# The last two batches of an attention and spiking feed-forward kernel: the second product of batch 14 moved between the two halves of the last batch, with count buffers of the last batch's own

## The chip, the cores and the metric

The kernel runs on one core of a Trainium2 chip. Its engines are TensorE (PE, matrix products; its weight loads are shown as PEld), VectorE (DVE), ScalarE (ACT), GpSimd (POOL), and SyncE (SP), which only issues transfers here. They run at the same time and are ordered by semaphores that the kernel writes out by hand. The metric is the device time of one execution in microseconds (us), and the median over runs is used.

## The reference

The input is 16 batches of 256 tokens with 128 features. For each batch:

```python
x = x + layernorm(attention(layernorm(x)))       # 16 heads, exp features, linear attention
x = x + layernorm(ffn(layernorm(x)))
```

The part that this change touches is the feed-forward half:

```python
h = square(relu(x @ W_fc.T))                     # 128 -> 512
y = h @ W_proj.T                                 # 512 -> 128
for _ in range(5):                               # leaky membrane with reset
    reset = (mem > 1)
    mem = 0.9 * mem + y - reset
    spikes += (mem > 1)
out = x + layernorm(spikes / 5)
```

With a constant `y`, the number of spikes in five steps depends on `y` alone, so the kernel counts how many of five fixed thresholds `y` exceeds. It leaves out the division by 5, which the layer norm removes when its epsilon is scaled by 25.

## The kernel before

A batch passes through about a dozen stages, and the kernel is a software pipeline over batches: each engine has its own hand-written list of stages, in which step `t` of a loop works on different stages of up to nine batches (`for t in range(STEPS)`). Nothing reorders the lists: an engine runs its instructions in the order in which they are written, and a wait stops all that stands behind it on that engine. Most buffers are doubled and picked by the parity of the batch.

After the loop stands a tail, again written out by hand, for the batches that are still in the pipeline. `LAST` is batch 15. In the tail, batch 15 is worked on in two halves `h` of 128 tokens each (functions whose names begin with `last_`, with PSUM banks from `tail_bank`), while batches 12 to 14 still go as whole batches of 256 tokens. The stages at the end of each batch are:

- PE, first feed-forward product: `ffn_in(b)` (L996), `last_ffn_in(h)` (L1038).
- ACT, relu and square of it: `rectify` (L670) and `square` (L677), `last_rectify_square(h)` (L705 and L708). The result is `hsq`.
- PE, second product: `ffn_out(b)` (L1009), `last_ffn_out(h)` (L1045).
- ACT, scaling of the product to `y_sb`: `scale_y(b)` (L686), `last_scale_y(h)` (L715).
- DVE, counting: `count_spikes(b)` is one comparison (L1262) and four instructions that compare and add (L1265), which alternate between two buffers `cnt`; `last_count(h)` does so for 128 tokens (L1330, L1333). Then come the statistics of the counts (L1163 and L1171; L1303 and L1308), which give mean and variance in `mv`.
- POOL: reciprocal standard deviation `rstd` from the variance (`power`, L427 and L429; `last_power`, L500 and L502), and the negated mean `nmean` (L454; L515).
- the output, `(cnt - mean) * rstd + x1`: for batches 0 to 13 on POOL (`output`, L462 and L467), for batch 14 on DVE (`output`, L1281 and L1285) and for the halves of batch 15 on DVE (`last_output(h)`, L1344 and L1347). `cn` is the one buffer between its two steps. SP then stores `xo`.

At the end of the tail DVE's list is: count batch 13 and its statistics, the same for batch 14, `last_count(0)`, `last_count(1)`, output of batch 14, `last_output(0)`, `last_output(1)`. POOL's list is: output of batch 12, `last_inverse_var_x1` for both halves, `rstd` and `nmean` and output of batch 13, `rstd` and `nmean` of batch 14, then `rstd` and `nmean` of each half of batch 15. The counts of batch 15 use the buffers `cnt[1]`, which those of batch 13 used; so `last_count` begins with `wait(dve, s_cn, 2 * (b - 1))`, a wait until POOL has read batch 13's counts (L462).

Of the kernel before, what the change touches and what calls it, by code (L numbers as in the profile page):

```python
# [8 lines left out]
ALU = mybir.AluOpType  # L9
# [3 lines left out]
P = 128  # L13
EPS_LN = 1e-5
EPS_FAVOR = 1e-6
BETA = 0.9
NUM_STEPS = 5
# [60 lines left out]
def sandwich_kernel(nc, x, front, bias, masks, rest, indicator, out, HD, M):  # L78
    NB, N, D = x.shape
    H = D // HD  # L80
    FF = 512
    NT = N // P
# [17 lines left out]
    with ExitStack() as ctx:  # L100
        def sb(name, shape, dt=F32):
            return ctx.enter_context(nc.sbuf_tensor(name, shape, dt))

        def two(name, shape, dt=F32):
            return [sb(f"{name}{i}", shape, dt) for i in range(2)]
# [87 lines left out]
        hsq = two("hsq", [P, FC, N])  # L193
        y_sb = two("y_sb", [P, NT * D])
        cnt = [two(f"cnt{i}_", [P, NT * D]) for i in range(2)]
        cn = sb("cn", [P, NT, D])
        xo = two("xo", [P, NT, D])

# [207 lines left out]
        def _(pool):  # L406
# [44 lines left out]
            @batch  # L451
            def rstd_spikes(b):
                power(3, b, EPS_LN * NUM_STEPS * NUM_STEPS, neg_half)
                pool.tensor_scalar(nmean[b % 2][:, :], mv[3][b % 2][:, :, 0], -1.0, None, ALU.mult).then_inc(s_nmean, 1)  # L454
# [57 lines left out]

            def last_rstd_spikes(h):
                last_power(3, h, EPS_LN * NUM_STEPS * NUM_STEPS, neg_half)
                pool.tensor_scalar(nmean[LAST % 2][:, h:h + 1], mv[3][LAST % 2][:, h:h + 1, 0], -1.0, None,  # L515
                                   ALU.mult).then_inc(s_nmean, 1)

            for t in range(STEPS):
                inverse_var_x1(t - 5)
# [14 lines left out]
                last_inverse_var_x1(h)  # L534
            rstd_spikes(LAST - 2)
            output(LAST - 2)
            rstd_spikes(LAST - 1)
            for h in range(NT):
                last_rstd_spikes(h)

# [1 line left out]
        def _(act):  # L542
# [136 lines left out]
            @batch  # L679
            def scale_y(b):  # L680
                p = b % 2
                act.wait_ge(s_y, b + 1)
                act.wait_ge(s_rstd[2], b + 1)
                wait(act, s_cnt, NUM_STEPS * upto(b - 1))
                for t in range(NT):
                    act.activation(y_sb[p][:, t * D:(t + 1) * D], one_bank(Y, b)[:, t * D:(t + 1) * D], ACT.Copy,  # L686
                                   scale=rstd[2][p][:, t:t + 1]).then_inc(s_ysb, 1)
# [67 lines left out]
            for h in range(NT):  # L755
                last_x1_t(h)
            square(LAST - 1)
            for h in range(NT):
                last_rectify_square(h)
            scale_y(LAST - 1)  # L760
            for h in range(NT):
                last_scale_y(h)

        @block.tensor
        def _(pe):
# [343 lines left out]
            keep_busy(2)  # L1109
            for h in range(NT):  # L1110
                last_x1_transpose(h)
            for h in range(NT):
                last_ffn_in(h)
            ffn_out(LAST - 1)
            for h in range(NT):
                last_ffn_out(h)

        @block.vector
        def _(dve):
# [154 lines left out]
            def output(b):  # L1274
                p = b % 2
                dve.wait_ge(s_rstd[3], b + 1)
                dve.wait_ge(s_nmean, b + 1)
                wait(dve, s_xo, b)
                wait(dve, s_store[p], 16 * (b // 2))
                for t in range(NT):  # L1280
                    dve.tensor_scalar(cn[:, t, :], cnt[p][0][:, t * D:(t + 1) * D], nmean[p][:, t:t + 1],  # L1281
                                      rstd[3][p][:, t:t + 1], ALU.add, ALU.mult).then_inc(s_cn, 1)
                dve.wait_ge(s_cn, 2 * (b + 1))
                dve.wait_ge(s_x1, 2 * (b + 1))
                dve.tensor_tensor(xo[p][:, :, :], cn[:, :, :], x1[b % N1][:, :, :], ALU.add).then_inc(s_xo, 1)  # L1285
# [37 lines left out]

            def last_count(h):
                b = LAST
                c = [a[:, h * D:(h + 1) * D] for a in cnt[b % 2]]
                y = y_sb[b % 2][:, h * D:(h + 1) * D]
                dve.wait_ge(s_ysb, 2 * b + h + 1)
                wait(dve, s_cn, 2 * (b - 1))
                dve.tensor_scalar(c[0], y, thresholds[0], None, ALU.is_gt).then_inc(s_cnt, 1)  # L1330
                for n in range(1, NUM_STEPS):
                    dve.wait_ge(s_cnt, NUM_STEPS * (b + h) + n)
                    dve.scalar_tensor_tensor(c[n % 2], y, thresholds[n], c[(n - 1) % 2], ALU.is_gt,  # L1333
                                             ALU.add).then_inc(s_cnt, 1)
                dve.wait_ge(s_cnt, NUM_STEPS * (b + h + 1))
                last_stats(3, h, c[0])

            def last_output(h):
                b, p = LAST, LAST % 2
                dve.wait_ge(s_rstd[3], b + h + 1)  # L1340
                dve.wait_ge(s_nmean, b + h + 1)
                wait(dve, s_xo, b)
                wait(dve, s_store[p], 16 * (b // 2))
                dve.tensor_scalar(cn[:, h, :], cnt[p][0][:, h * D:(h + 1) * D], nmean[LAST % 2][:, h:h + 1],  # L1344
                                  rstd[3][p][:, h:h + 1], ALU.add, ALU.mult).then_inc(s_cn, 1)
                dve.wait_ge(s_cn, 2 * b + h + 1)
                dve.tensor_tensor(xo[p][:, h, :], cn[:, h, :], x1[b % N1][:, h, :], ALU.add).then_inc(s_last, 1)  # L1347

# [107 lines left out]
```

## Time and profile before

| | us |
|---|---|
| median of 3 runs | 246.03 (245.01 to 246.08) |
| the profiled execution's own time | 244.46 |
| its span, from first to last instruction | 242.6 |
| PE busy | 220.4 (91%) |
| DVE busy | 198.7 (82%) |
| ACT busy | 177.1 (73%) |
| POOL busy | 141.7 (58%) |

A profile shows one execution. Busy shares are averages over the whole span. The change touches only the last 18 us of it, so the timeline of those, engine by engine, is what is read here: a row has a start, a duration, and in brackets how long the engine had been idle and what ended that. A row can stand for several instructions (x4) that follow each other; the time from one row to the next is what a chain costs.

### The profile page before, as it was taken

The page shows a single profiled execution, that of the slowest core. Times are in us where ns is not written, and L with a number is a line of the kernel's source. Part 1 is how long each engine was busy: PE and PEld are TensorE (multiplying, and loading weights), DVE is VectorE, ACT ScalarE, POOL GpSimd, SP SyncE. Part 2 cuts the span into 40 slices and gives each one's busy share as a digit, 9 for nine tenths or more (in the row PEclk, how much of TensorE's full clock was granted, in tenths as well). Part 3 has the DMA queues.
Part 4 walks back from the last instruction along what each step waited for, and adds up shares of the span by engine and source line. Part 5 has one row for each costly group of instructions (what it writes and reads, how often), then busy time and mean ns, then how long its engine had stood idle before and what let it go on. Part 6 is the DMA issues. An engine that isn't in the chain of part 4 may idle for free.

```text
span 242.6 us, 7528 instructions
## 1 busy us (share of the span) xinstructions
PE 220.4 (91%) x2524; PEld 160.9 (66%) x2524; DVE 198.7 (82%) x588; ACT 177.1 (73%) x349; POOL 141.7 (58%) x436
## 2 busy tenths in 40 slices
PE   8889879899999999999999999999999999989900
PEld 2544637577777777776777777777778776766900
DVE  3437877777798999998998989898989898966785
ACT  3544767697979797978788797979797867783800
POOL 7405152716158676675757575757585675664872
PEclk9999988999999999999999999999999999999995
DMA  6265221223031223223141414141422120000001
GB/s 156 98 195 176 64 93 45 87 68 107 26 108 53 81 69 89 92 67 110 43 132 43 135 47 130 46 130 46 132 69 89 45 66 24 0 26 3 22 22 43
DMA packets 23302, 18.67 MB, mean 77 GB/s; under 512 B 2145, under 2 KB 22754, under 8 KB 23266
## 3 DMA queue, kind: packets, MB, share of 16 engines
q1 hardware_dynamic: 23122, 17.81, 23.9%
q8 instruction: 21, 0.34, 0.6%
q10 hardware_dynamic: 144, 0.39, 0.6%
q14 instruction: 15, 0.12, 0.2%
HBM read 11.90 MB, written 6.29 MB: 75 GB/s over the span
## 4 chain that ended last, share of the span: by engine, by line
PE 68%; DVE 9%; issue 7%; POOL 6%; DMA 4%; ACT 3%; SPq 1%; POOLq 0%; DVEq 0%
PE wide L996 10%; PE wide L1009 7%; PE wide L920 7%; PE wide L826 7%; PE wide L802 6%; PE wide L942 5%; PE wide L875 3%; PE wide L976 3%; PE wide L906 3%; DMA stack<-parts_dram 3%; PE wide L814 3%; PE wide L882 3%; PE wide L955 2%; DVE nmax_k L1187 2%; PE wide L930 2%
## 5 line engine op out<-in xcount | busy, mean ns | idle before, releaser
L1187 DVE TENSOR_REDUCE nmax_q<-wide 128x16 f32<-128x1024 f32 x32 | 38.9, 1219 | 14.6 <-PE wide L826 14.6
L427 POOL TENSOR_SCALAR var<-mv 128x2 f32<-128x2 f32 x61 | 13.4, 220 | 50.1 <-issue 34.6
L1187 DVE TENSOR_REDUCE nmax_k<-wide 128x16 f32<-128x1024 f32 x32 | 37.7, 1219 | 3.8 <-PE wide L826 3.4
L429 POOL TENSOR_TENSOR rstd<-var,neg_half 128x2 f32<-128x2 f32 x46 | 32.9, 715 | 3.8
L626 ACT ACTIVATE eq_t<-wide 128x1024 f32<-128x1024 f32 x32 | 30.8, 1012 | 3.4 <-PE wide L882 3.2
L634 ACT ACTIVATE ek<-wide 128x1024 f32<-128x1024 f32 x32 | 31.0, 1021 | 0.6 <-PE wide L906 0.6
L1009 PEld LDWEIGHTS wide<-cst,hsq 128*128 128x128 f32 x240 | 28.8, 192 | 1.8 <-ACT hsq L677 1.3
L1009 PE MATMUL wide<-cst,hsq 128*128 128x128 f32 x240 | 29.5, 276 | 0.0
L996 PE MATMUL wide<-x_t,wfc_t 128*128 128x256 f32 x120 | 29.4, 388 | 0.0
L1265 DVE SCALAR_TENSOR_TENSOR cnt<-y_sb,cnt 128x256 f32<-128x256 f32 x60 | 25.9, 431 | 2.1
L996 PEld LDWEIGHTS wide<-x_t,wfc_t 128*128 128x128 f32 x120 | 21.6, 189 | 8.6 <-ACT x_t L665 6.3
L826 PE MATMUL wide<-pst,stack 64*128 64x128 f16 x512 | 22.7, 219 | 1.9 <-DMA stack<-parts_dram 1.2
L618 ACT ACTIVATE parts_kt<-wide 128x128 bf16<-128x128 bf16 x32 | 7.7, 275 | 19.4 <-PE wide L896 19.4
L826 PEld LDWEIGHTS wide<-pst,stack 64*128 64x128 f16 x512 | 15.1, 94 | 9.6 <-issue 5.5
L670 ACT ACTIVATE relu<-wide 128x1024 f32<-128x1024 f32 x15 | 15.4, 1024 | 5.4 <-PE wide L996 5.4
L1171 DVE BATCH_NORM_AGGREGATE mv<-st 128x2 f32<-128x6 f32 x122 | 17.7, 177 | 1.1 <-DVE st L1163 0.7
L575 ACT ACTIVATE xn<-xin,shift,rstd 128x128 f32<-128x128 f32 x32 | 14.0, 487 | 6.2 <-POOL shift L439 6.2
L920 PE MATMUL wide<-ek,vaug 128*32 128x129 f32 x512 | 18.3, 285 | 0.2 <-ACT ek L634 0.2
L802 PE MATMUL wide<-xn_t,wqk_t 128*128 128x256 f32 x64 | 18.0, 404 | 0.3
L942 PE MATMUL wide<-eq_t,kvb 128*32 128x256 f32 x256 | 17.1, 385 | 0.8 <-ACT kvb L642 0.8
L473 POOL CAST parts_k<-nmax_k 128x16 bf16<-128x16 f32 x32 | 6.3, 198 | 19.5 <-DVE nmax_k L1187 18.3
L802 PEld LDWEIGHTS wide<-xn_t,wqk_t 128*128 128x128 f32 x64 | 10.8, 189 | 7.5 <-issue 6.0
(145 smaller groups left out, 500.6 us busy)
## 6 DMA issues: line engine op xcount, KB each, us to landing
stack<-parts_dram SPq DMA_DIRECT2D x64, 128.0 KB, 2.6
xin<-in_x_dram SPq DMA_DIRECT2D x16, 128.0 KB, 2.1
parts_dram<-hi SPq DMA_DIRECT2D x16, 128.0 KB, 2.4
parts_dram<-lo SPq DMA_DIRECT2D x16, 128.0 KB, 2.2
out_dram<-xo SPq DMA_DIRECT2D x15, 128.0 KB, 2.3
cst<-in_rest_dram ACTq DMA_DIRECT2D x1, 384.0 KB, 3.8
cst<-in_front_dram SPq DMA_DIRECT2D x1, 320.0 KB, 3.1
ind<-in_indicator_dram SPq DMA_DIRECT2D x1, 256.0 KB, 3.3
```

The costliest lines, as they stand in the source:

```text
L429: pool.tensor_tensor(rstd[k][p][:, :], var[k][:, :], exponent[:, :], ALU.pow).then_inc(s_rstd[k], 1)
L626: act.activation(eq_t[b % 2][:, :, :].rearrange("p (e h i) n -> p e h (i n)", e=NE, h=2)[:, :, j, :], two_banks((FT0, FT1)[j], b).rearrang ...
L634: act.activation(ek[b % 2][:, t, :, 0:2 * M], two_banks((FK0, FK1)[t], b).rearrange("p (n c) -> p n c", n=NP), ACT.Exp, scale=EXP_SCALE).t ...
L802: mm = pe.matmul(one_bank(QK, b)[:, j * N:(j + 1) * N], wqk_t[:, j, :], xn_t[b % 2][:, :], start=True, stop=True)
L826: mm = pe.matmul(w[:, c:c + 2 * M], stack[p][64 * e:64 * (e + 1), i, j, t * P:(t + 1) * P], pst[64 * e:64 * (e + 1), :], start=(i == 0), s ...
L920: mm = pe.matmul(one_bank(KV, b)[c * PW:(c + 1) * PW, r * MW:(r + 1) * MW], vaug[p][:, t * NP + n, :], ek[p][:, t, n, :], start=(t == 0 an ...
L942: mm = pe.matmul(one_bank(OUT, b)[c * PW:(c + 1) * PW, r * N:(r + 1) * N], kvb[p][:, n, :], eq_t[p][:, n, :], start=(r == 0), stop=True, t ...
L996: mm = pe.matmul(two_banks(FF1, b)[:, c * N:(c + 1) * N], wfc_t[:, c, :], x1_t[b % 2][:, :], start=True, stop=True)
L1009: mm = pe.matmul(one_bank(Y, b)[:, t * D:(t + 1) * D], hsq[b % 2][:, c, t * P:(t + 1) * P], wpr_t[:, c, :], start=(c == 0), stop=(c == FC ...
L1171: dve.bn_aggr(mv[k][p][:, t, :], st[k][:, t, :]).then_inc(s_mv[k], 1)
L1187: dve.tensor_reduce(nm[:, t, :], w.rearrange("p (h m) -> p h m", h=H), AX_X, ALU.max, negate=True).then_inc(s_done[t], 1)
L1265: dve.scalar_tensor_tensor(c[n % 2][:, :], y, thresholds[n], c[(n - 1) % 2][:, :], ALU.is_gt, ALU.add).then_inc(s_cnt, 1)
```

## The change

Three things are changed, all in the tail. On PE and ACT, batch 14's second product and its scaling are moved in between the two halves of batch 15's first product and its relu and square. The counts of batch 15 get two buffers `cnt_last` of their own, and the wait for batch 13's output goes. On DVE, the outputs of batches 14 and 15 subtract the mean in `mv` instead of adding `nmean`, so that POOL no longer computes `nmean` for these and DVE doesn't wait for it.

```diff
+        cnt_last = two("cnt_last", [P, NT * D])
...
             def last_rstd_spikes(h):
                 last_power(3, h, EPS_LN * NUM_STEPS * NUM_STEPS, neg_half)
-                pool.tensor_scalar(nmean[LAST % 2][:, h:h + 1], mv[3][LAST % 2][:, h:h + 1, 0], -1.0, None,
-                                   ALU.mult).then_inc(s_nmean, 1)
...
             output(LAST - 2)
-            rstd_spikes(LAST - 1)
+            power(3, LAST - 1, EPS_LN * NUM_STEPS * NUM_STEPS, neg_half)
...
             square(LAST - 1)
-            for h in range(NT):
-                last_rectify_square(h)
+            last_rectify_square(0)
             scale_y(LAST - 1)
+            last_rectify_square(1)
...
-            for h in range(NT):
-                last_ffn_in(h)
+            last_ffn_in(0)
             ffn_out(LAST - 1)
+            last_ffn_in(1)
...
             def output(b):
                 dve.wait_ge(s_rstd[3], b + 1)
-                dve.wait_ge(s_nmean, b + 1)
...
-                    dve.tensor_scalar(cn[:, t, :], cnt[p][0][:, t * D:(t + 1) * D], nmean[p][:, t:t + 1],
-                                      rstd[3][p][:, t:t + 1], ALU.add, ALU.mult).then_inc(s_cn, 1)
+                    dve.tensor_scalar(cn[:, t, :], cnt[p][0][:, t * D:(t + 1) * D], mv[3][p][:, t, 0:1],
+                                      rstd[3][p][:, t:t + 1], ALU.subtract, ALU.mult).then_inc(s_cn, 1)
...
             def last_count(h):
-                c = [a[:, h * D:(h + 1) * D] for a in cnt[b % 2]]
+                c = [a[:, h * D:(h + 1) * D] for a in cnt_last]
                 dve.wait_ge(s_ysb, 2 * b + h + 1)
-                wait(dve, s_cn, 2 * (b - 1))
...
             def last_output(h):
-                dve.wait_ge(s_nmean, b + h + 1)
...
-                dve.tensor_scalar(cn[:, h, :], cnt[p][0][:, h * D:(h + 1) * D], nmean[LAST % 2][:, h:h + 1],
-                                  rstd[3][p][:, h:h + 1], ALU.add, ALU.mult).then_inc(s_cn, 1)
+                dve.tensor_scalar(cn[:, h, :], cnt_last[0][:, h * D:(h + 1) * D], mv[3][p][:, h, 0:1],
+                                  rstd[3][p][:, h:h + 1], ALU.subtract, ALU.mult).then_inc(s_cn, 1)
```

On PE, the last products of the program before; `x_t` is batch 15's transposed input, and of the two `hsq` rows L1009 is batch 14 and L1045 is batch 15:

```order
L1038 MATMUL wide<-x_t,wfc_t 128x128 [waits s_x1t_sb]
L1038 MATMUL wide<-x_t,wfc_t 128x128 x3
L1038 MATMUL wide<-x_t,wfc_t 128x128 [waits s_x1t_sb]
L1038 MATMUL wide<-x_t,wfc_t 128x128 x3
L1009 MATMUL wide<-cst,hsq 128x128 [waits s_relu,s_hsq]
L1009 MATMUL wide<-cst,hsq 128x128 x7
```

The same place on PE after the change, where the lines have moved up by one:

```order
L1037 MATMUL wide<-x_t,wfc_t 128x128 [waits s_x1t_sb]
L1037 MATMUL wide<-x_t,wfc_t 128x128 x3
L1008 MATMUL wide<-cst,hsq 128x128 [waits s_relu,s_hsq]
L1008 MATMUL wide<-cst,hsq 128x128 x7
L1037 MATMUL wide<-x_t,wfc_t 128x128 [waits s_x1t_sb]
L1037 MATMUL wide<-x_t,wfc_t 128x128 x3
```

Batch 14's eight products now stand ahead of the second half's four. What follows (L1045, both halves) stands where it stood.

On ACT, the same place before; `y_sb0` is batch 14, `wide1` the halves of batch 15:

```order
L677 ACTIVATE hsq0<-relu 128x1024 [waits s_y,s_relu]
L705 ACTIVATE relu<-wide1 128x4x128 [waits s_y,s_hsq,s_ff1]
L708 ACTIVATE hsq1<-relu 128x4x128 [waits s_relu]
L705 ACTIVATE relu<-wide1 128x4x128 [waits s_ff1]
L708 ACTIVATE hsq1<-relu 128x4x128 [waits s_relu]
L686 ACTIVATE y_sb0<-wide0,rstd2_0 128x128 [waits s_cnt,s_rstd2,s_y]
L686 ACTIVATE y_sb0<-wide0,rstd2_0 128x128
```

And after the change:

```order
L676 ACTIVATE hsq0<-relu 128x1024 [waits s_y,s_relu]
L704 ACTIVATE relu<-wide1 128x4x128 [waits s_y,s_hsq,s_ff1]
L707 ACTIVATE hsq1<-relu 128x4x128 [waits s_relu]
L685 ACTIVATE y_sb0<-wide0,rstd2_0 128x128 [waits s_cnt,s_rstd2,s_y]
L685 ACTIVATE y_sb0<-wide0,rstd2_0 128x128
L704 ACTIVATE relu<-wide1 128x4x128 [waits s_ff1]
L707 ACTIVATE hsq1<-relu 128x4x128 [waits s_relu]
```

The scaling of batch 14 now stands ahead of the relu and square of the second half.

## Rows read from the trace of the kernel before

**Rows 1.** The chain that ended last: start us, duration us, what.

```profile
232.46 0.46 POOL cn L462
...
239.98 0.29 DVE xo L1347
```

**Rows 2.** Timeline of DVE, the tail: start us, duration us, then as said above.

```profile
225.43 2.07 DVE L1265 SCALAR_TENSOR_TENSOR cnt<-y_sb,cnt 128x256 f32<-128x256 f32 x4
...
229.63 0.30 DVE L1262 TENSOR_SCALAR cnt<-y_sb 128x256 f32<-128x256 f32 x1 [1.39 <-ACT y_sb L686]
229.96 1.81 DVE L1265 SCALAR_TENSOR_TENSOR cnt<-y_sb,cnt 128x256 f32<-128x256 f32 x4
...
232.22 0.28 DVE L1171 BATCH_NORM_AGGREGATE mv<-st 128x2 f32<-128x6 f32 x2
233.02 0.78 DVE L1330 TENSOR_SCALAR cnt<-y_sb 128x128 f32<-128x128 f32 x1 [0.52 <-POOL cn L462]
...
235.60 0.18 DVE L1308 BATCH_NORM_AGGREGATE mv<-st 128x2 f32<-128x6 f32 x1
235.70 0.19 DVE L1330 TENSOR_SCALAR cnt<-y_sb 128x128 f32<-128x128 f32 x1
...
238.38 0.43 DVE L1285 TENSOR_TENSOR xo<-cn,x 128x256 f32<-128x256 f32 x1
239.01 0.35 DVE L1344 TENSOR_SCALAR cn<-cnt,nmean,rstd 128x128 f32<-128x128 f32 x1 [0.21 <-POOL nmean L515]
```

**Rows 3.** Timeline of POOL, the end of its list.

```profile
231.50 0.35 POOL L454 TENSOR_SCALAR nmean<-mv 128x2 f32<-128x2 f32 x1
232.03 0.88 POOL L462 TENSOR_SCALAR cn<-cnt,nmean,rstd 128x128 f32<-128x128 f32 x2 [0.18 <-POOL nmean L454]
232.99 0.72 POOL L467 TENSOR_TENSOR xo<-cn,x 128x256 f32<-128x256 f32 x1
...
234.12 0.71 POOL L429 TENSOR_TENSOR rstd<-var,neg_half 128x2 f32<-128x2 f32 x1
...
238.21 0.57 POOL L502 TENSOR_TENSOR rstd<-var,neg_half 128x1 f32<-128x1 f32 x1
```

**Rows 4.** Timeline of PE and of ACT where the products are moved.

```profile
225.09 2.05 PE L1038 MATMUL wide<-x_t,wfc_t 128*128 128x128 f32 x16
226.98 1.95 PE L1009 MATMUL wide<-cst,hsq 128*128 128x128 f32 x16
...
225.26 1.05 ACT L677 ACTIVATE hsq<-relu 128x1024 f32<-128x1024 f32 x1
...
227.55 0.58 ACT L705 ACTIVATE relu<-wide 128x512 f32<-128x512 f32 x1
228.16 0.63 ACT L708 ACTIVATE hsq<-relu 128x512 f32<-128x512 f32 x1
228.97 0.63 ACT L686 ACTIVATE y_sb<-wide,rstd 128x128 f32<-128x128 f32 x2 [0.18 <-PE wide L1009]
...
230.76 0.37 ACT L715 ACTIVATE y_sb<-wide,rstd 128x128 f32<-128x128 f32 x1 [0.53 <-PE wide L1045]
```

**Rows 5.** Shortest, median and longest (ns) of L1265 and L462, 205 us on.

```profile
L1265 DVE SCALAR_TENSOR_TENSOR cnt<-y_sb,cnt x16: 424/426/560, 208.0 to 231.3; 128x256 f32<-128x256 f32 x16
...
L462 POOL TENSOR_SCALAR cn<-cnt,nmean,rstd x6: 449/450/605, 213.7 to 232.5; 128x128 f32<-128x128 f32 x6
```

**Rows 6.** Stretches: busy us of PE, PEld, DVE, ACT, POOL, granted clock, DMA share, GB/s.

```profile
31.00:34.60 3.60, 2.16 (x13) 0.91 (x11) 2.98 (x8) 1.99 (x6) 2.32 (x11) 1.00 0.36 118
34.60:38.00 3.40, 3.26 (x44) 2.14 (x44) 1.86 (x5) 2.76 (x6) 1.32 (x4) 0.50 0.03 7
...
216.00:222.00 6.00, 5.16 (x47) 3.99 (x48) 4.88 (x20) 3.63 (x10) 1.90 (x4) 1.00 0.08 22
```

**Rows 7.** Timeline of PE: one kind of product in two places.

```profile
36.20 1.95 PE L920 MATMUL wide<-ek,vaug 128*32 128x129 f32 x32
...
212.29 1.09 PE L920 MATMUL wide<-ek,vaug 128*32 128x129 f32 x32
```

## The prediction

> **What bounds the kernel now.** The page says that PE is busy 91% of the time, but the change leaves the first 225 us alone, so I read only the tail: first the chain that ended last, then the timelines of DVE, POOL, PE and ACT.
>
> The chain's end is DVE work: the last `xo` ends at 239.98 + 0.29 = 240.27 [rows 1], and what follows is the last stores, the same before and after. Backwards from there DVE runs without a hole worth naming down to 233.02, where `last_count(0)` starts. There DVE had waited 0.52 us for POOL's `cn` of batch 13 [rows 2], which ends at 232.46 + 0.46 = 232.92 [rows 1]. Before that DVE counts batch 14 from 229.63, and for that it had waited 1.39 us for ACT's `y_sb` [rows 2]. So two waits stand on the path of DVE, and the rest of the tail is DVE at work. A third loss hides in a duration: the comparison L1330 takes 0.78 us at 233.02, but 0.19 us at 235.70, on the same shape [rows 2]. At 233.02 POOL's `xo` is running, from 232.99 to 233.71 [rows 3], and the comparison ends at 233.80, just behind it.
>
> **The move of batch 14's product.** L1009 starts at 226.98, right behind the 16 matmul passes of L1038. Its input `hsq` is ready at 225.26 + 1.05 = 226.31 [rows 4]. With one half of L1038 (8 passes, half of the 1.89 us between the two starts, so until 226.04) ahead of it, `ffn_out(14)` waits for `hsq` and starts at 226.31 plus a semaphore of about 0.05, 226.36. Starting cold it takes as long as L1038, 2.05 us, and not the 1.95 of a start in the stream [rows 4]: it ends at 228.41. ACT starts `y_sb` 0.04 after the end (before: 228.93 to 228.97), so at 228.45 instead of 228.97, and ACT is free for it, since relu and square of the first half end some 0.4 us ahead of that, where those of the second half did not yet begin. Gain at DVE's first count of batch 14: **0.52 us** (229.63 to 229.11). Bounds: 0.62 if the cold start costs nothing, 0.4 if the semaphore takes twice as long. Nothing else hides it, since DVE is idle until then.
>
> What the move delays: the second half's first product now runs from about 228.25 to 229.31; relu 0.58 and square 0.63 with their gaps [rows 4] end near 230.60. ACT's list has `y_sb` of the first half behind that: it ends near 231.06, where before it ended at 230.23. `ffn_out` of the second half ends near 231.81, its `y_sb` near 232.22 instead of 230.76 + 0.37 = 231.13 [rows 4]. DVE needs them at 231.90 and 234.4 (below). Both are covered, the first by 0.84 us and the second by over 2 us.
>
> **The wait for batch 13's output.** Counting batch 14 and its statistics takes as long as before; the last aggregates start at 232.22 and 232.32 and end at 232.50 [rows 2]. The next comparison can start 0.10 behind the start of an aggregate (235.60 to 235.70 [rows 2]), so at 232.42 by the old clock instead of 233.02: **0.60 us**. By the new one it is 231.90.
>
> **The comparison that stood behind POOL's xo.** At 231.90 that `xo` is far off, so the comparison takes 0.19 instead of 0.78: **0.59 us**, if it isn't blocked by something else.
>
> **What takes its place.** POOL is not made earlier: `nmean` of batch 13 ends at 231.85, `cn` runs from 232.03 to 232.91, `xo` from 232.99 to 233.71 [rows 3]. Before, DVE sat idle beside `cn`. Now the whole of `last_count(0)` runs beside `cn`, `cn` and `xo`. The nearest row is the count of batch 13: its four instructions at 225.43 took 2.07 us, with POOL's output of batch 12 beside them, against 1.81 for the same four at 229.96 [rows 2]; the longest single one is 560 ns against a median of 426 [rows 5], so 0.13 for each that fell beside a `cn`. In `last_count(0)` about three of the four fall beside `cn` or `xo`: 3 x 0.13 = 0.40 us, **a cost of 0.40**. Lower bound 0.13 (only one is hit, the pieces are half as long). Upper bound: the comparison starts just behind `cn` and waits out one of its instructions, 0.45 [rows 5], which makes 0.85. It starts at 231.90 by my sum and `cn` at about 232.0, so the order of the two is close to even; I take the nearest row, 0.40, and keep 0.85 in the range. POOL is slowed too, by perhaps 0.25 (a `cn` took up to 605 ns against 450 [rows 5]), so it has `rstd` of batch 14 near 235.1 instead of 234.83 [rows 3]. DVE's output of batch 14 asks for it only at 236.5.
>
> The Trainium skill, in SBUF — State Buffer, section "Who interferes with whom", has it that VectorE and GpSimd share one pair of SBUF ports under an exclusive lock, taken by a `tensor_scalar` in its fast mode or an instruction with two SBUF inputs, and that whichever starts first keeps it for the whole instruction while the other stands still. The 0.78 us comparison agrees with that; the 560 ns instructions don't, since a full block by a 450 ns `cn` would cost far more than 0.13. By the page's rule the sum would be that of the second rival below.
>
> **The means.** On POOL three instructions go (0.24 us each or so), all off the path: POOL's `rstd` of the second half ends at 238.21 + 0.57 = 238.78 [rows 3], ahead even of `last_output(0)` at 239.01 [rows 2], and as both hang on DVE's counts they move together and the margin stays. What DVE gains is one semaphore less ahead of `last_output(0)`: the 0.21 us between 238.81 and 239.01 [rows 2] is a chain of waits that had all been met, apart from DVE's own `xo`. I take **0.08 us** off it; bounds 0 and 0.2. `cn` with a subtraction has the same shape and the same two scalar operands, so no change.
>
> **The sum**: 0.52 + 0.60 + 0.59 + 0.08 - 0.40 = 1.39 us. DVE's own times then are: comparison of `last_count(0)` 231.90, of `last_count(1)` 234.4 (2.09 clean plus 0.40), output of batch 14 at 236.4, last `xo` ending near 238.9. The profiled execution took 244.46 at a span of 242.6; it would take 243.07. The runs shown have a median 1.57 us above that execution, so on the median's scale it is 246.03 - 1.39 = **244.6 us**. Its own range: 0.4 + 0.60 + 0.59 + 0 - 0.85 = 0.74 at the low end and 0.62 + 0.60 + 0.59 + 0.2 - 0.13 = 1.88 at the high end, 244.15 to 245.3.
>
> **The rivals.**
>
> *The block moves, but the move of the product doesn't pay.* The 0.52 is absent because `ffn_out(14)` isn't earlier at DVE: it was held by `hsq` in any case, or PE's queue has the loads in such an order that they wait. Against it: `hsq` is ready 0.67 us ahead of the product's start [rows 4]. Then 1.39 - 0.52 = 0.87, 245.2 us. Here the change doesn't fully do what it says. Chance 0.13.
>
> *POOL keeps DVE out until it is done.* The comparison at 231.90 loses to `cn`, as it lost to `xo` before, and isn't let in between the instructions that follow; or each of the four that follow is held for a whole POOL instruction. In place of the wait for POOL's `cn` stands a block by `cn`, `cn` and `xo`, and `last_count(0)` is again at 233.8 behind its comparison. All that is left is the 0.08: 246.03 - 0.08 = 245.95 us. For it: the one time that a comparison met a big POOL instruction it was held for 0.59 us, right to its end [rows 2, 3]. Against it: 2.07 against 1.81 [rows 2]. This is what the page's rule gives. Chance 0.18.
>
> *TensorE's clock falls in the new holes* (the slower side). PE now stands still from 226.15 to 226.36 and again near 230.4. If the granted clock fell at the first, from 1.00 to 0.50, that is from 2.4 to 1.2 GHz, products would take 1.95 / 1.09 = 1.8 times as long [rows 7]: `ffn_out(14)` would last 3.5 us, `y_sb` would come 1.0 us later than before, and the second half of batch 15, behind it in both lists, near 235.7. DVE would then start batch 14 at 230.6, `last_count(0)` at 233.4, and its last `xo` would end near 240.55: 0.3 us slower, 246.3. It decides from where `y_sb` of batch 14 is more than 1.2 us late. For it: the clock did fall once, at 34.6 us, after a stretch with PE busy 2.16 of 3.60 us [rows 6]. Against it: at 216 to 222 PE was busy 5.16 of 6.00 us and stayed at 1.00 [rows 6], and the new tail is as dense as that. Chance 0.04.
>
> **How the numbers follow.** The forecast has 0.65, the rivals 0.13, 0.18 and 0.04. What can be told from no change is 0.5%, 1.23 us, and the forecast of 1.39 lies just beyond that. Of the forecast's 0.65 about 0.47 lies beyond (0.52 with what a lucky median adds), of the rivals next to nothing: faster 0.52. Within: 0.44. Slower: 0.04, from the clock and from the scatter of the runs (245.01 to 246.08). The range takes the forecast's own, reaches up to the second rival, and down by some of that scatter: 243.8 to 246.0.
>
> **What would show each step.** L1008 starts at 226.4 by the old clock with a wait for `hsq`, and DVE's wait before batch 14's first comparison shrinks from 1.39 to about 0.87. There is no wait before `last_count(0)`, and its comparison takes 0.19. The four that follow it are longer than the 0.29 of the second half, by 0.40 together; if the comparison shows 0.6 or more, the lock decides. DVE has no wait for `y_sb` of batch 15 nor for `rstd`, and PE's clock stays at 1.00 until after the last product. I am wrong if DVE shows a wait behind 231.9, or if the sum from its first comparison of batch 14 to its last `xo` (10.64 us before) isn't near 9.8.

## The result, and the profile after

| | before | after |
|---|---|---|
| median, 22 runs each | 244.84 us (242.63 to 247.83) | 242.82 us (240.94 to 244.70) |
| ratio | | 0.9933, 95% interval 0.9906 to 0.9959 |
| profiled execution: time, span | 244.46, 242.6 us | 242.35, 240.4 us |

The change makes the kernel faster by 0.67% (0.41 to 0.94%), 1.65 us of 244.84, with 1.00 to 2.30 us in the interval; the two medians in the table differ by 2.02 us. The ratio, here and in the experiments, leaves out runs in a slower state, those more than 1.5% above the fastest run of their kernel (three before and one after here). The forecast of the gain, 1.39 us, is inside the interval. The forecast of the time is not right: 242.82 lies below the range of 243.8 to 246.0.

DVE's timeline in the changed kernel, from its count of batch 14 to the end (start us, duration us, instruction, idle time before it):

```profile
228.94 0.29 DVE L1261 TENSOR_SCALAR cnt<-y_sb 128x256 f32<-128x256 f32 x1 [0.87 <-ACT y_sb L685]
229.27 1.81 DVE L1264 SCALAR_TENSOR_TENSOR cnt<-y_sb,cnt 128x256 f32<-128x256 f32 x4
...
231.73 0.19 DVE L1327 TENSOR_SCALAR cnt_last<-y_sb 128x128 f32<-128x128 f32 x1
231.96 1.41 DVE L1330 SCALAR_TENSOR_TENSOR cnt_last<-y_sb,cnt_last 128x128 f32<-128x128 f32 x4
...
233.93 0.19 DVE L1327 TENSOR_SCALAR cnt_last<-y_sb 128x128 f32<-128x128 f32 x1
234.16 1.28 DVE L1330 SCALAR_TENSOR_TENSOR cnt_last<-y_sb,cnt_last 128x128 f32<-128x128 f32 x4
...
235.91 0.60 DVE L1279 TENSOR_SCALAR cn<-cnt,mv,rstd 128x128 f32<-128x128 f32 x2
236.55 0.43 DVE L1283 TENSOR_TENSOR xo<-cn,x 128x256 f32<-128x256 f32 x1
237.07 0.34 DVE L1340 TENSOR_SCALAR cn<-cnt_last,mv,rstd 128x128 f32<-128x128 f32 x1
...
238.03 0.29 DVE L1343 TENSOR_TENSOR xo<-cn,x 128x128 f32<-128x128 f32 x1
```

The wait before batch 14's count is 0.87 where it was 1.39, the wait before `last_count(0)` is gone, and its comparison takes 0.19 where it took 0.78 [rows 2]. No wait is left from 228.94 on.

PE and ACT where the products are moved, the same kernel:

```profile
224.92 1.16 PE L1037 MATMUL wide<-x_t,wfc_t 128*128 128x128 f32 x8
226.20 2.05 PE L1008 MATMUL wide<-cst,hsq 128*128 128x128 f32 x16
228.08 1.06 PE L1037 MATMUL wide<-x_t,wfc_t 128*128 128x128 f32 x8
...
228.28 0.63 ACT L685 ACTIVATE y_sb<-wide,rstd 128x128 f32<-128x128 f32 x2 [0.80 <-PE wide L1008]
```

The cold start of L1008 takes the 2.05 us that were forecast, and everything here is 0.17 us early, as the whole of this execution is: L1037 starts at 224.92, L1038 did at 225.09 [rows 4]. To be rid of such shifts, I measure each kernel's **tail** below as one stretch: from the start of the first half's product of batch 15 to the end of the last `xo`. Before it is 225.09 to 240.27, 15.18 us; after, 224.92 to 238.32, **13.40 us**. That is a gain of 1.78 us in the tail.

POOL, the same kernel, from `rstd` of batch 13 on:

```profile
230.79 0.86 POOL L430 TENSOR_TENSOR rstd<-var,neg_half 128x2 f32<-128x2 f32 x1
...
232.19 1.04 POOL L463 TENSOR_SCALAR cn<-cnt,nmean,rstd 128x128 f32<-128x128 f32 x2 [0.18 <-POOL nmean L455]
233.32 0.72 POOL L468 TENSOR_TENSOR xo<-cn,x 128x256 f32<-128x256 f32 x1
...
236.76 0.69 POOL L503 TENSOR_TENSOR rstd<-var,neg_half 128x1 f32<-128x1 f32 x1
```

It is 0.16 us later with `cn` than before [rows 3] although this execution is 0.17 us early, and its last `rstd` ends at 237.45, 0.2 us before DVE's `last_output(1)` starts at 237.66. DVE doesn't wait for POOL yet, but POOL is the next bound.

### The profile page after: what moved, and what is told of

It is laid out like the page before. It is cut to its first block and busy times, and to the rows that moved or that the text cites. A ratio compares the mean times of both kernels' runs of the same rounds, so it can differ in the third digit from the quotient of the medians.

```text
span 240.4 us, 7518 instructions
## 1 busy us (share of the span) xinstructions
PE 220.0 (92%) x2521; PEld 160.5 (67%) x2524; DVE 198.1 (82%) x588; ACT 177.0 (74%) x349; POOL 141.9 (59%) x433
## 5 line engine op out<-in xcount | busy, mean ns | idle before, releaser
L1186 DVE TENSOR_REDUCE nmax_q<-wide 128x16 f32<-128x1024 f32 x32 | 38.9, 1219 | 14.6 <-PE wide L825 14.5
L1008 PEld LDWEIGHTS wide<-cst,hsq 128*128 128x128 f32 x240 | 28.8, 192 | 2.1 <-ACT hsq L676 1.6
L1008 PE MATMUL wide<-cst,hsq 128*128 128x128 f32 x240 | 29.6, 276 | 0.1
L574 ACT ACTIVATE xn<-xin,shift,rstd 128x128 f32<-128x128 f32 x32 | 14.1, 490 | 6.6 <-POOL shift L440 6.6
L919 PE MATMUL wide<-ek,vaug 128*32 128x129 f32 x512 | 17.4, 276 | 0.6 <-ACT ek L633 0.6
```

The source lines that it names most:

```text
L919: mm = pe.matmul(one_bank(KV, b)[c * PW:(c + 1) * PW, r * MW:(r + 1) * MW], vaug[p][:, t * NP + n, :], ek[p][:, t, n, :], start=(t == 0 an ...
L1008: mm = pe.matmul(one_bank(Y, b)[:, t * D:(t + 1) * D], hsq[b % 2][:, c, t * P:(t + 1) * P], wpr_t[:, c, :], start=(c == 0), stop=(c == FC ...
L1186: dve.tensor_reduce(nm[:, t, :], w.rearrange("p (h m) -> p h m", h=H), AX_X, ALU.max, negate=True).then_inc(s_done[t], 1)
```

## The experiments

### The kernel before against itself

Nothing is edited.

> The kernel before, unchanged, against itself. What failed in the forecast is the step from the profiled execution to the median: 246.03 was the median of three runs, and 22 runs have 244.84. Theory: single executions of one kernel scatter by more than the gain (242.6 to 247.8 so far), so a median of three or five is off by up to 1 us or so: the ratio's interval holds 1.000, and the medians of the two sides differ by up to 1 us, with neither at 246.0. Rival: the level is steady within a session and the change gained more than the 1.4 us worked out, up to 3 us: then the two sides agree within 0.3 us and lie near 246. In the profile the stretch from the start of L1038 to the end of the last xo is 15.18 us again by either theory, if the tail is steady within 0.05 us.

Measured: 244.44 us median of 12 against 245.31 for the 35 runs of the same kernel beside it, ratio 0.9985 (0.9945 to 1.0025); tail 15.16 us. Single runs lie between 242.7 and 247.4 us, but for one of 712.34 us, whose cause is not known. Taken three by three in their order, those beside it have medians from 243.3 to 246.1 us. A median of three is thus uncertain by more than the change is worth, and the level of 246.03 that the forecast started from was such a median. The theory holds, and the steady level of the rival falls. Its other half, that the change gained more than 1.39 us, isn't settled here; the tail settles it below.

### Only the order

```diff
-            for h in range(NT):
-                last_ffn_in(h)
+            last_ffn_in(0)
             ffn_out(LAST - 1)
+            last_ffn_in(1)
...
-            for h in range(NT):
-                last_rectify_square(h)
+            last_rectify_square(0)
             scale_y(LAST - 1)
+            last_rectify_square(1)
```

> Only the move of batch 14's product and of its scaling; batch 15's counts still use batch 13's buffers, and the means are added as before. Theory: the waits stand in series, so DVE's count of batch 14 starts 0.52 us earlier, but last_count(0) waits for POOL's cn of batch 13 as before, and POOL is not earlier (in the changed kernel it is 0.3 us later, since the count of batch 14 now runs beside its rstd). The stretch from the start of L1038's first half to the end of the last xo is 15.2 to 15.5 us (15.18 before), the time unchanged or up to 0.3 us longer. Rival: the move is worth its 0.52 by itself: 14.66.

Measured: ratio 1.0017 (0.9970 to 1.0063), tail 15.44 us, 0.26 longer than before. DVE's timeline in it:

```profile
229.58 0.29 DVE L1262 TENSOR_SCALAR cnt<-y_sb 128x256 f32<-128x256 f32 x1 [0.86 <-ACT y_sb L686]
...
233.77 0.78 DVE L1330 TENSOR_SCALAR cnt<-y_sb 128x128 f32<-128x128 f32 x1 [1.32 <-POOL cn L462]
```

The wait for `y_sb` shrinks by 0.53 and the wait for POOL's `cn` grows from 0.52 to 1.32, so the gain is given back in the next wait and 0.26 more with it. POOL reaches its `cn` 0.27 us later after the start of the tail than before (7.21 us, before 6.94). Two of its rows beside the count of batch 14 have grown, the `rstd` to 0.72 us and the `var` to 0.50:

```profile
230.03 0.72 POOL L502 TENSOR_TENSOR rstd<-var,neg_one 128x1 f32<-128x1 f32 x1
230.83 0.50 POOL L427 TENSOR_SCALAR var<-mv 128x2 f32<-128x2 f32 x1
```

Before, the same two took:

```profile
229.52 0.55 POOL L502 TENSOR_TENSOR rstd<-var,neg_one 128x1 f32<-128x1 f32 x1
230.16 0.31 POOL L427 TENSOR_SCALAR var<-mv 128x2 f32<-128x2 f32 x1
```

So POOL is slowed as the count of batch 14 moves against it. Alone, the move is worth nothing. One of the 12 runs took 524.51 us, and its cause is not known.

### Only the count buffers

```diff
+        cnt_last = two("cnt_last", [P, NT * D])
...
-                c = [a[:, h * D:(h + 1) * D] for a in cnt[b % 2]]
+                c = [a[:, h * D:(h + 1) * D] for a in cnt_last]
-                wait(dve, s_cn, 2 * (b - 1))
```

> Only the count buffers of batch 15's own, without the wait for batch 13's output; products in the old order, means added. Theory: the wait of 0.60 us goes, and the comparison no longer stands behind POOL's xo (0.59), but at 232.4 by the old clock it meets POOL's cn (232.03 to 232.91), and by what the comparison behind xo shows it is held for up to 0.45 us. The stretch is 15.18 - 1.19 + 0.1 to 0.6, so 14.1 to 14.6 us. Rival (POOL keeps DVE out until cn, cn and xo are done): 15.1. Rival (no hold by cn, 0.13 for the four that follow as in the changed kernel): 14.1.

Measured: ratio 0.9968 (0.9935 to 1.0000), tail 14.58 us: 0.60 less, at the far end of what was expected (14.1 to 14.6), but what is held is another instruction. Both rivals, 15.1 and 14.1, fall. DVE and POOL in it, then the first two of DVE's four adds by themselves:

```profile
233.30 0.19 DVE L1330 TENSOR_SCALAR cnt_last<-y_sb 128x128 f32<-128x128 f32 x1
233.53 1.89 DVE L1333 SCALAR_TENSOR_TENSOR cnt_last<-y_sb,cnt_last 128x128 f32<-128x128 f32 x4
...
232.91 0.90 POOL L463 TENSOR_SCALAR cn<-cnt,nmean,rstd 128x128 f32<-128x128 f32 x2 [0.18 <-POOL nmean L455]
233.89 0.72 POOL L468 TENSOR_TENSOR xo<-cn,x 128x256 f32<-128x256 f32 x1
...
233.53 0.42 DVE L1333 SCALAR_TENSOR_TENSOR cnt_last<-y_sb,cnt_last 128x128 f32<-128x128 f32 x1
233.98 0.78 DVE L1333 SCALAR_TENSOR_TENSOR cnt_last<-y_sb,cnt_last 128x128 f32<-128x128 f32 x1
```

The comparison is not held although `cn` runs (0.19 at 233.30). The four adds take 1.89 instead of 1.27. The first, beside the second `cn`, takes 0.42 instead of 0.29. The second starts 0.09 us behind the start of POOL's `xo` and takes 0.78, as long as the comparison did in the kernel before, which started 0.02 behind it. So of the 1.19 us, 0.6 is lost again to being held. One of the 12 runs took 311.47 us, and its cause is not known.

### Order and buffers together

Both edits above, the means still added.

> Order and buffers together, means added as before. Theory: all but what the means bring, so the stretch is the changed kernel's 13.40 plus about 0.1: 13.5 us, that is 1.68 below before. Rival: the means matter by the three instructions that leave POOL, which is busy without a hole from 228 on; then rstd and nmean of batch 15's second half come late for last_output(1), and the stretch is 13.7 to 14.0.

Measured: ratio 0.9928 (0.9890 to 0.9966), tail 13.87 us. The rival won: the means are worth 0.46 us of the tail on top of the other two, not 0.1. The ratios of the times (0.9928, and 0.9933 for the changed kernel) can't tell the two apart. Its last rows on POOL and DVE:

```profile
238.37 0.57 POOL L503 TENSOR_TENSOR rstd<-var,neg_half 128x1 f32<-128x1 f32 x1
238.91 0.26 POOL L516 TENSOR_SCALAR nmean<-mv 128x1 f32<-128x1 f32 x1
...
239.28 0.35 DVE L1344 TENSOR_SCALAR cn<-cnt_last,nmean,rstd 128x128 f32<-128x128 f32 x1 [0.19 <-POOL nmean L516]
```

Here DVE waits 0.19 us for `nmean` of the last half, which POOL, with no gap above 0.2 us since batch 12, has at 239.17. With the waits gone from DVE's list, POOL is at the end of the path.

### Only the means

```diff
             def last_rstd_spikes(h):
                 last_power(3, h, EPS_LN * NUM_STEPS * NUM_STEPS, neg_half)
-                pool.tensor_scalar(nmean[LAST % 2][:, h:h + 1], mv[3][LAST % 2][:, h:h + 1, 0], -1.0, None,
-                                   ALU.mult).then_inc(s_nmean, 1)
...
-            rstd_spikes(LAST - 1)
+            power(3, LAST - 1, EPS_LN * NUM_STEPS * NUM_STEPS, neg_half)
...
-                dve.wait_ge(s_nmean, b + 1)
```

and `ALU.subtract` of `mv` in both of DVE's output functions, as in the change.

> Only the means: subtracted from mv on DVE, the three nmean instructions on POOL gone; order and count buffers as before. Theory: POOL is ahead of DVE here by the wait for batch 13's output, so the stretch is 15.18 - 0.1: 15.05 to 15.1 us. Rival (they are worth the 0.46 us here too by which the changed kernel, 13.41, is ahead of order and buffers alone, 13.87): 14.7.

Measured in one execution of 244.00 us: tail 14.96 us, 0.22 less than before. That is twice what the theory said (0.1) and half of what the rival said (0.48); neither holds. `last_output(0)` follows 0.52 us behind the start of batch 14's `xo` where it took 0.63 before (238.38 to 239.01 [rows 2]):

```profile
238.20 0.43 DVE L1282 TENSOR_TENSOR xo<-cn,x 128x256 f32<-128x256 f32 x1
238.72 0.35 DVE L1340 TENSOR_SCALAR cn<-cnt,mv,rstd 128x128 f32<-128x128 f32 x1
```

That is 0.11. Another 0.07 lies between the last statistics and the output of batch 14 (0.18 before, 237.56 to 237.74; 0.11 here, 237.45 to 237.56), and 0.03 in the adds beside which POOL's `nmean` ran (1.31 to 1.28).

### The changed kernel again

> The changed kernel, unchanged, a second time. In the profiled execution its stretch from the start of the first half's product of batch 15 to the end of the last xo was 13.41 us against 15.18. Theory: the tail is steady and the scatter of the times is made in the first 20 us (in the first five executions profiled after the first, batch 0's second product started anywhere from 55.7 to 57.0 us, and from there each kernel kept step), so the stretch is 13.41 within 0.05 and the ratio near 0.993, its interval reaching some 0.4% to both sides. Rival: the tail itself varies, and the stretch is off by 0.3 or more.

Measured: 242.45 us median of 12, ratio 0.9925 (0.9888 to 0.9962); tail 13.39 us. The tail agrees within 0.02 us; the rival falls.

### The count made to meet POOL's output

The changed kernel with one wait more, so that the count of batch 15 begins while POOL is in its second `cn`:

```diff
             def last_count(h):
                 dve.wait_ge(s_ysb, 2 * b + h + 1)
+                wait(dve, s_cn, 2 * (b - 2) + 1)
                 dve.tensor_scalar(c[0], y, thresholds[0], None, ALU.is_gt).then_inc(s_cnt, 1)
```

> The changed kernel, but last_count(0) begins only when POOL has finished the first of its two cn instructions of batch 13, so that DVE's comparison falls into the second, and what follows into POOL's xo. The question is how a DVE instruction fares that starts while POOL is in one. Theory A (held to the end of that one POOL instruction and done 0.08 to 0.14 us after it, as the comparison and an add met by xo were): comparison 0.45 to 0.5 us, the first add about 0.8, the next three 0.29: stretch about 15.2 us, all of the gain gone by 0.8 us of delay. Theory B (the comparison, with one input, isn't held by cn, adds are): comparison 0.19, stretch 14.9. Theory C (slowed in proportion only, by 0.13 each): 14.5.

Measured in one execution of 244.12 us: tail 14.72 us. DVE and POOL, and the first two of DVE's adds by themselves:

```profile
233.16 0.23 DVE L1328 TENSOR_SCALAR cnt_last<-y_sb 128x128 f32<-128x128 f32 x1 [0.89 <-POOL cn L463]
233.42 1.72 DVE L1331 SCALAR_TENSOR_TENSOR cnt_last<-y_sb,cnt_last 128x128 f32<-128x128 f32 x4
...
232.60 0.93 POOL L463 TENSOR_SCALAR cn<-cnt,nmean,rstd 128x128 f32<-128x128 f32 x2 [0.18 <-POOL nmean L455]
233.62 0.72 POOL L468 TENSOR_TENSOR xo<-cn,x 128x256 f32<-128x256 f32 x1
...
233.42 0.29 DVE L1331 SCALAR_TENSOR_TENSOR cnt_last<-y_sb,cnt_last 128x128 f32<-128x128 f32 x1
233.74 0.75 DVE L1331 SCALAR_TENSOR_TENSOR cnt_last<-y_sb,cnt_last 128x128 f32<-128x128 f32 x1
```

By the total, B (14.9) and C (14.5) are about as near and A (15.2) misses; the rows decide. The comparison starts at 233.16 inside the second `cn` (until 233.53) and takes 0.23, so it is hardly held, against A. The add at 233.74, 0.12 us behind the start of `xo`, takes 0.75 instead of 0.29, against C. B is nearest, but it had adds held by `cn` too, and the first add, which starts at 233.42 while `cn` runs, takes 0.29. The meeting with `xo` costs 0.46 us. This tail is 1.32 us longer than the changed kernel's: the comparison starts 0.97 later, of which 0.89 is the wait, and takes 0.04 longer, and the four adds take 1.72 instead of 1.41.

### POOL's output of batch 13 cut short

```diff
+                w = 2 if b == LAST - 2 else D
...
-                    pool.tensor_scalar(cn[:, t, :], cnt[p][0][:, t * D:(t + 1) * D], nmean[p][:, t:t + 1],
+                    pool.tensor_scalar(cn[:, t, 0:w], cnt[p][0][:, t * D:t * D + w], nmean[p][:, t:t + 1],
...
-                pool.tensor_tensor(xo[p][:, :, :], cn[:, :, :], x1[b % N1][:, :, :], ALU.add)
+                pool.tensor_tensor(xo[p][:, :, 0:w], cn[:, :, 0:w], x1[b % N1][:, :, 0:w], ALU.add)
```

> The changed kernel, with POOL's output of batch 13 cut to two columns of each half (the rest of that batch's output is left out), so that nothing big runs on POOL beside last_count(0). Theory: DVE loses only 0.13 us to it in the changed kernel, at its fourth add, so the stretch is 13.26 against 13.40. Rival: the two engines slow each other in more places, and it is 13.0 or less.

This version leaves out all but two columns of each half of batch 13's output. Measured in one execution of 242.13 us: tail 13.29 us (237.81 + 0.29 less 224.81), 0.11 less than the changed kernel. The theory (13.26) comes near and the rival falls: what the edit takes away cost DVE about 0.1 us in the changed kernel.

```profile
231.84 1.31 DVE L1331 SCALAR_TENSOR_TENSOR cnt_last<-y_sb,cnt_last 128x128 f32<-128x128 f32 x4
...
232.07 0.88 POOL L464 TENSOR_SCALAR cn<-cnt,nmean,rstd 128x2 f32<-128x2 f32 x2 [0.18 <-POOL nmean L455]
233.04 0.21 POOL L469 TENSOR_TENSOR xo<-cn,x 128x4 f32<-128x4 f32 x1
```

POOL's `xo` falls from 0.72 to 0.21 us, but its two `cn` take 0.88 us for 2 columns, as they do for 128 in the kernel before. So `cn` still runs beside the count here, and only its reading of the data is shorter.

### The warm-up left out

The kernel before without the eight products on idle data at its start:

```diff
             wait(pe, s_warm, 1)
-            keep_busy(8)
             wait(pe, s_brow, 16)
```

> The kernel before without its first eight warm-up products (on idle data, at 1.2 us); tail as before. In nine executions profiled the scatter of the level arose ahead of 58 us: the products of L778 took 0.91 us for two where the granted clock was at full speed by then and 1.65 where not, and the first lo came at 9.1 to 11.4 us; from batch 0's second product to the last ones it was 169.1 us each time. Theory: the clock rises only some time after PE has become busy, and that moment decides the level; without the warm-up the first lo starts at 12 us or later in every execution, and the time is 1 to 3 us longer, with the tail's stretch 15.16. Rival: the moment doesn't hang on what PE does, and the first lo comes at 9 to 11.4 us with the time unchanged, since the eight products lie ahead of the first data.

Measured: 245.80 us median of 12, ratio 1.0048 (1.0010 to 1.0086); tail 15.16. The time is longer, by 1.2 us at the middle of the interval, but in the one execution profiled the first `lo` (an intermediate of batch 0 that DVE writes) came at 10.4 us, not at 12 or later. Neither text has both right. The warm-up is worth about 1 us on average, and what decides where in 9 to 11.4 us the first `lo` falls is open.

### A version that goes on

Batches 13 and 14 get `(cnt - mean) * rstd` on ACT, POOL adds `x1` for batch 13 behind the `rstd` of batch 14, and DVE puts out the first half of batch 15 ahead of batch 14. The edit is against the changed kernel; `shift_spikes` multiplies `nmean` and `rstd` on POOL:

```diff
+            for b in (LAST - 2, LAST - 1):
+                act.wait_ge(s_shift3, b - LAST + 3)
+                for t in range(NT):
+                    act.activation(cn_act[b % 2][:, t, :], cnt[b % 2][0][:, t * D:(t + 1) * D], ACT.Identity,
+                                   bias=shift3[b % 2][:, t:t + 1],
+                                   scale=rstd[3][b % 2][:, t:t + 1]).then_inc(s_cn_act, 1)
...
-            output(LAST - 2)
+            shift_spikes(LAST - 2)
             power(3, LAST - 1, EPS_LN * NUM_STEPS * NUM_STEPS, neg_half)
-            for h in range(NT):
-                last_rstd_spikes(h)
+            pool.wait_ge(s_cn_act, NT)
...
+            pool.tensor_tensor(xo[1][:, :, :], cn_act[1][:, :, :], x1[(LAST - 2) % N1][:, :, :],
+                               ALU.add).then_inc(s_xo, 1)
+            last_rstd_spikes(0)
+            pool.tensor_scalar(nmean[0][:, :], mv[3][0][:, :, 0], -1.0, None, ALU.mult).then_inc(s_nmean, 1)
+            shift_spikes(LAST - 1)
+            last_rstd_spikes(1)
...
-            output(LAST - 1)
-            for h in range(NT):
-                last_output(h)
+            last_output(0)
+            dve.wait_ge(s_cn_act, 2 * NT)
...
+            dve.tensor_tensor(xo[0][:, :, :], cn_act[0][:, :, :], x1[(LAST - 1) % N1][:, :, :],
+                              ALU.add).then_inc(s_xo, 1)
+            last_output(1)
```

> The changed kernel with (cnt - mean) * rstd of batches 13 and 14 on ACT, which is idle there, as rstd * cnt + shift with the shift from POOL; POOL only adds x1 for batch 13 and does so behind the rstd of batch 14; the first half of batch 15 is put out before batch 14. Theory: DVE is the bound from batch 14's count on, and 0.6 us of its work go, but POOL then sets the end by rstd of batch 15's second half: the stretch is 12.8 to 12.95 us against 13.41, 0.5 us less. Rival: POOL's two more small instructions and the hop over ACT eat it, and it is 13.3 to 13.6.

Measured: 241.64 us median of 6, ratio to before 0.9897 (0.9849 to 0.9945); tail 12.89 us, 0.5 less than the changed kernel, as expected. It beats the kernel before; its interval and that of the changed kernel overlap, and that it beats this one too rests on the tail of one execution, where those of the other two kernels repeated within 0.02 us. DVE and POOL in it:

```profile
231.60 1.27 DVE L1355 SCALAR_TENSOR_TENSOR cnt_last<-y_sb,cnt_last 128x128 f32<-128x128 f32 x4
233.43 0.46 DVE L1352 TENSOR_SCALAR cnt_last<-y_sb 128x128 f32<-128x128 f32 x1
...
233.09 0.72 POOL L552 TENSOR_TENSOR xo<-cn_act,x 128x256 f32<-128x256 f32 x1
```

The first half's adds are undisturbed (1.27). The comparison of the second half now starts 0.34 us into POOL's `xo`, which ends at 233.81, and takes 0.46 instead of 0.19: it ends 0.08 behind `xo`, one more case of the same kind.

## Why the prediction missed, point by point

**The level, which failed.** The step "on the median's scale it is 246.03 - 1.39 = 244.6 us", and with it the range that "reaches down by some of that scatter", took a median of three runs as known. The same kernel had 244.84 over 22 runs and 245.31 over 35. With 244.84 the same sum gives 243.45; the measured 242.82 is 0.63 below. So the level isn't all that failed: the forecast's own range of the gain, 0.74 to 1.88 us, would from 244.84 have reached down to 242.96 only. The traces have the rest: the tail gained 1.78 where the sum has 1.39, and 0.31 us came after it; both are taken up below.

The executions profiled show where single runs part. In the table, "front" is the duration of the two products of L778 at 5 to 6 us, "batch 0" the start of its second product, "to the tail" from there to batch 15's first product:

| execution | front | batch 0 | to the tail | tail |
|---|---|---|---|---|
| before | 0.91 | 55.92 | 169.17 | 15.18 |
| before, again | 1.65 | 56.33 | 169.08 | 15.16 |
| after | 0.91 | 55.73 | 169.19 | 13.40 |
| after, again | 1.65 | 58.33 | 169.15 | 13.39 |
| going on (ACT) | 0.91 | 55.48 | 169.09 | 12.89 |

169 us of the pipeline keep step within 0.12 us, and each kernel's tail within 0.02. All that differs between executions of one kernel, 2.6 us between the two of the changed one, arises in the first 58 us. The rows of PE at the same place, in the first and the second execution of the changed kernel:

```profile
5.69 0.91 PE L777 MATMUL wide<-cst 128*128 128x384 f32 x2
```

```profile
6.27 1.65 PE L777 MATMUL wide<-cst 128*128 128x384 f32 x2
```

The same two products take 1.8 times as long in the second. That is the ratio of one kind of product at 0.50 and at 1.00 of the clock in [rows 7], 1.95 / 1.09, so a clock that had not risen yet is the likely cause. It isn't shown: the trace's records of the granted clock begin at 5.0 us in the first execution and at 9.4 us in the second, with full speed in both, and say nothing of the time before. And the granted clock fell to 0.50 for 3.4 us near 35 us in some executions, as in that of before [rows 6], but not in others. For this stretch, the first execution of the changed kernel and then the second:

```profile
34.60:38.00 3.40, 2.71 (x57) 1.99 (x59) 2.53 (x9) 2.63 (x6) 1.34 (x4) 1.00 0.03 7
```

```profile
34.60:38.00 3.40, 2.72 (x25) 1.36 (x26) 2.22 (x9) 2.27 (x4) 1.33 (x7) 0.82 0.27 84
```

The 0.82 is a fall that began later within this stretch, at 36.7 us by the trace's records. The long front and the fall together stand beside the latest batch 0 of the table, 58.33. But they don't give the whole order: the last row of the table has the short front and the fall (granted clock 0.53 in this stretch) and yet the earliest batch 0. What makes all the scatter of the runs is open.

**The move of the product: right.** Forecast 0.52, measured 4.54 less 4.02 from product to count, 0.52. The first of the rivals falls. That the move's gain hangs on the removed wait wasn't said in the prediction; alone it made the tail 0.26 longer.

**The wait and the comparison: right.** 0.60 and 0.59 were forecast. The comparison starts 231.73 - 224.92 = 6.81 us into the tail, 7.93 before; less the 0.52 that is 0.60. It took 0.19.

**What takes its place: mis-sized.** Forecast a cost of 0.40, "3 x 0.13". The four adds took 1.41 against 1.31 before and 1.28 undisturbed, so 0.10 to 0.13: one of the four was hit, not three. It was the lower bound. The four adds and the two `cn` of the changed kernel, each by itself:

```profile
231.96 0.29 DVE L1330 SCALAR_TENSOR_TENSOR cnt_last<-y_sb,cnt_last 128x128 f32<-128x128 f32 x1
232.19 0.56 POOL L463 TENSOR_SCALAR cn<-cnt,nmean,rstd 128x128 f32<-128x128 f32 x1 [0.18 <-POOL nmean L455]
232.29 0.30 DVE L1330 SCALAR_TENSOR_TENSOR cnt_last<-y_sb,cnt_last 128x128 f32<-128x128 f32 x1
232.62 0.29 DVE L1330 SCALAR_TENSOR_TENSOR cnt_last<-y_sb,cnt_last 128x128 f32<-128x128 f32 x1
232.74 0.50 POOL L463 TENSOR_SCALAR cn<-cnt,nmean,rstd 128x128 f32<-128x128 f32 x1
232.95 0.42 DVE L1330 SCALAR_TENSOR_TENSOR cnt_last<-y_sb,cnt_last 128x128 f32<-128x128 f32 x1
```

Three of them start while a `cn` runs, as the prediction said, but two of these take 0.30 and 0.29, and only the last takes 0.42. The price of 0.13 was right for one hit by `cn`, and wrong for `xo`, which costs 0.46 to 0.59 where a DVE instruction starts within 0.12 us behind its start. POOL pays too: its two `cn` took 0.56 and 0.50 us where they took 0.45 each before [rows 5]. So the cost depends on where in POOL's instruction DVE's starts; a rule for `cn` isn't shown. In the changed kernel `xo` starts when DVE has begun its last add, and the statistics that follow aren't held.

The Trainium skill, in SBUF — State Buffer, section "Who interferes with whom", says that a DVE instruction with two SBUF inputs contends with a GpSimd instruction that reads SBUF, under an exclusive lock. Beside `xo` the traces agree: adds that started behind its start ended only behind its end, after 0.75 and 0.78 us. Beside `cn` they don't: adds with two inputs that started while it ran took 0.30 and 0.29 in the changed kernel, and a one-input comparison took 0.23 against 0.19 with 0.37 of `cn` to go. What the prediction made of the rule, that DVE would be kept out through `cn`, `cn` and `xo`, came nowhere.

**The means: mis-sized.** Forecast 0.08 from one semaphore. Measured 0.22 alone and 0.46 beside the other two. Without the waits DVE saves 0.11 ahead of `last_output(0)` and 0.07 ahead of the output of batch 14, which the prediction didn't count. The profile puts the first of these gaps down to POOL's `nmean`; but with order and buffers together it is 0.21 us too, where that half's `nmean` had been done since 237.78 and DVE's own `xo` since 238.21. The other 0.28 are the wait that `last_output(1)` loses: its `cn` stands 0.87 behind that of `last_output(0)` with order and buffers together, and 0.59 in the changed kernel. The sentence that POOL's `rstd` and `last_output` "move together and the margin stays" was wrong: POOL's list had become the later of the two, since the removed waits had been DVE's slack towards it. The tail is then 0.52 + 0.60 + 0.59 - 0.13 + 0.21 = 1.79, measured 1.78; the last term is 0.03 + 0.07 + 0.11, the three places of the run with only the means. Of the prediction's 1.39 the cost is off by 0.27 and the means by 0.13. Its own sign of being wrong is met: from DVE's first comparison of batch 14 to its last `xo` it is 9.38 us, not 9.8.

**What follows the last `xo`, put at nothing.** The prediction has it that what follows "is the last stores, the same before and after". Between the end of the last `xo` and the end of the span lie 2.33 to 2.35 us in all kernels that still compute `nmean` for the halves of batch 15 (240.27 to 242.6 before) and 2.03 to 2.04 in those that don't (238.32 to 240.4). So the means give about 0.3 us more after the last compute instruction, also alone: from 2.34 to 2.03 in the run with only the means. The last store lands 1.5 us after its issue in both. The difference lies in POOL's two semaphore instructions of the closing barrier, where the engines wait for each other at the end: in the trace they stand 0.39 us apart before (242.12 and 242.51) and 0.08 after (240.17 and 240.26). Why is open.

**The clock: right.** PE's granted clock (the third figure from the end) stayed at 1.00 through the new holes, and L1037 of the second half took 1.06 us for 8 passes. That rival falls.

```profile
222.00:228.00 6.00, 5.41 (x35) 4.35 (x35) 4.86 (x18) 3.65 (x6) 4.90 (x10) 1.00 0.01 3
228.00:231.00 3.00, 2.54 (x23) 2.35 (x22) 2.00 (x6) 2.11 (x5) 2.48 (x6) 1.00 0.15 44
```

## What to carry to other kernels

Take waits in series as one: shortening the first alone gave nothing (the tail grew by 0.26 us), removing the second alone 0.60, both 1.31, and with the engine behind them relieved 1.78. When two waits go, look at once for the engine that they had been hiding, here POOL by three instructions of a quarter of a microsecond. And where runs of one kernel scatter by 1%, give the gain and the level as two forecasts, and compare kernels by a stretch of the trace that is steady.

## What was not expected of the hardware

- An instruction of VectorE on 128x128 that takes 0.19 or 0.29 us took 0.75 to 0.78 when it started within 0.12 us behind the start of a GpSimd add with two inputs of 0.72 us. It ended 0.08 to 0.15 us behind that one's end.
- GpSimd's `(cnt + nmean) * rstd` takes 0.44 to 0.45 us for 2 columns as for 128, so nearly all that it costs is not the data.
- Executions of one program part in their first microseconds: the same two products at 5 to 6 us took 0.91 or 1.65 us, and the records of the granted clock, at full speed, begin at 5.0 or at 9.4 us.
